# Five-node windows of a graph aggregation: three products per group instead of five, two groups per PSUM bank, later turns, and one block moved from gathered to dense

### What is the reference?

```python
def _gcn_conv(x, W, row, col, n_nodes):
    xl = x @ W.T
    deg = jax.ops.segment_sum(ones, col, num_segments=n_nodes)
    dis = jnp.where(deg > 0, deg ** (-0.5), 0.0)
    norm = dis[row] * dis[col]
    return jax.ops.segment_sum(xl[row] * norm[:, None], col, num_segments=n_nodes)

h = jax.nn.relu(_batchnorm(_gcn_conv(layernorm(x), W1, row, col, n), g1, b1))
h = _batchnorm(_gcn_conv(h, W2, row, col, n), g2, b2)
x = x + jax.nn.relu(h + layernorm(x))
x = x + ffn(layernorm(x))          # gelu(x W1 + b1), top-1 of 8 experts
```

### Which lines change?

- The first product of a group spans all 245 columns (its one-hot tile has zeros behind column 98), the second adds to columns 49 to 196 and the third to 147 to 245: three products with 490 columns in place of five with 343. The tile oh_k is laid out for this, and its zeros are written once.
- Two groups (30 nodes) share a bank. ScalarE unpacks both in one instruction: 5 units per block and not 9 groups; three banks hold six groups.
- VectorE's one-hot ring has 6 slots and not 4; that of the gathered rows 3 and not 4. Four of the first steps build 10 groups.
- The turns of the dense and the gathered block come together behind product 43 (before: behind 12 and 20), and ScalarE copies them out one step later. VectorE finishes both sums at spot 10 (before: 6 and 8). This holds for both aggregations.
- The first aggregation has 30 dense and 19 gathered blocks.

```diff
-SPOTS = (0, 1, 3, 4, 6, 7, 9, 10, 12)
-AHEAD = len(SPOTS)
-DENSE = (29, 30)
+SPOTS = (0, 1, 3, 4, 6, 7, 9, 10, 12, 13)
+AHEAD = GPB
+EXTRA = 4
+DENSE = (30, 30)
-OHR = 4
+OHR = 6
-GOR = 4
+GOR = 3
...
-    if n >= 3:
-        pe.wait_ge(a.s_adj, n - 2)
-    bank, made = m.ps[:, n % 3, :], 0
+    if opens and unit >= UNITS:
+        pe.wait_ge(a.s_adj, unit - UNITS + 1)
     for i in windows_of(g):
-        rows, keys, (c0, c1) = a.oh_r[:, n % OHR, i % ROLES, :], a.oh_k[:, n % OHR, i % ROLES, :], span(i)
-        if made > c0:
-            pe.matmul(bank[:, c0:made], rows, keys[:, 0:made - c0], start=False, stop=True)
-        last = pe.matmul(bank[:, made:c1], rows, keys[:, made - c0:c1 - c0], start=True, stop=i == windows_of(g)[-1])
-        made = c1
+        at, (c0, c1) = KEY_AT[i % ROLES], span(i) if i % ROLES else (0, KEYS)
+        col = g % UNIT * KEYS
+        last = pe.matmul(m.ps[:, unit % UNITS, col + c0:col + c1], a.oh_r[:, n % OHR, i % ROLES, :], a.oh_k[:, n % OHR, at:at + c1 - c0],
+                         start=opens and i == windows_of(g)[0], stop=closes and i == windows_of(g)[-1])
...
-                if g == 6 and 0 <= k - 2 < nd:
+                if g == 10 and 0 <= k - 2 < nd:
                     v_dense_out(dve, k - 2)
-                if g == 8:
                     for q in finished(k - 2):
                         v_gather_out(dve, q)
...
-                if c == 12 and i >= 1:
-                    turn_dense(pe, i - 1)
-                if c == 20:
-                    for g in finished(i - 1):
-                        turn_gather(pe, g, i)
+                if c == 43 and i >= 1:
+                    turn(pe, i - 1)
...
-                if g == 4 and 0 <= k - 2 < nd:
-                    a_out(act, p.dense[k - 2], 0, a.s_dtp, blk0 + k - 1, a.s_dout)
-                if g == 7:
-                    for q in finished(k - 2):
-                        a_out(act, q, C, a.s_gtp, gb0 + q + 1, a.s_gout)
+                if g == 4 and 0 <= k - 3 < nd:
+                    a_out(act, p.dense[k - 3], 0, a.s_dtp, blk0 + k - 2, a.s_dout)
+                    for q in finished(k - 3):
+                        a_out(act, q, C, a.s_dtp, blk0 + k - 2, a.s_gout)
```

More of the change, by code:

```diff
@@ L42 @@
 GPB = -(-NWIN // ROLES)
+UNIT = 2
+UPB = -(-GPB // UNIT)
+UNITS = 3
+KEY_AT = (0, KEYS, KEYS + 3 * NT)
+KEY_COLS = KEYS + 5 * NT
 STEPS = 14
-SPOTS = (0, 1, 3, 4, 6, 7, 9, 10, 12)
-AHEAD = len(SPOTS)
-DENSE = (29, 30)
+SPOTS = (0, 1, 3, 4, 6, 7, 9, 10, 12, 13)
+AHEAD = GPB
+EXTRA = 4
+DENSE = (30, 30)
 LAG = (3, 1)
@@ L61 @@
 GR = 6
-GOR = 4
+RING_AT = 5792
+GOR = 3
 XT = 16
@@ L289, in prepare @@
     assert take.next <= m.r2
-    take = Place(m, m.work)
+    take = Place(m, m.work - KI * NSB * 24)
     nodes, nodeh = take("nodes", [P, NT], F32), take("nodeh", [P, NT], F32)
@@ L308, in prepare @@
     shift, gain = take("t1_shift", [P, NT], F32), take("t1_gain", [P, NT], F32)
-    assert take.next <= m.work + 8192
+    assert take.next <= m.work + RING_AT
     S = m.short_sem
-    s_xd = S("a_xd")
+    s_xd, s_under = S("a_xd"), S("a_under")
     s_pad, s_dst, s_src, s_words, s_rows, s_kept = (S("a_" + n) for n in ("pad", "dst", "src", "words", "rows", "kept"))
@@ L554, in vector @@
         dve.memset(m.agg.oh_r[96:P, :, :, :], 1.0)
-        dve.memset(m.agg.oh_k[96:P, :, :, NT:], BASEONE)
-        dve.memset(m.agg.oh_k[96:P, :, 0, 0:NT], BASEONE)
-        dve.memset(m.agg.oh_k[96:P, :, 1:, 0:NT], 0.0)
+        dve.memset(m.agg.oh_k[96:P, :, 0:KEYS], BASEONE)
+        dve.memset(m.agg.oh_k[96:P, :, KEYS:], 0.0).then_inc(s_under, 1)
+        dve.wait_ge(s_under, 1)
+        dve.memset(m.agg.oh_k[0:P - 1, :, 2 * NT:KEYS], 0.0)
         dve.memset(ones16[:, :], 1.0)
@@ L777, in groups_of @@
         return range(0)
-    return range(min(GPB + AHEAD * step, GPB * NADJ), min(GPB + AHEAD * (step + 1), GPB * NADJ))
-PIECES = ((0, 30, 1), (30, 75, 4), (75, 105, 6), (105, P, GPB - 1))
+    start = lambda k: min(GPB + AHEAD * k + min(k, EXTRA), GPB * NADJ)
+    return range(start(step), start(step + 1))
+PIECES = ((0, 30, 0), (30, 60, 1), (60, 90, 2), (90, P, UPB - 1))
 NPIECE = len(PIECES)
@@ L788 @@
 assert all(groups_of(i).stop <= GPB * (PLACE[i] + 3) for i in range(DENSE[0]))
+assert all(len(groups_of(i)) <= len(SPOTS) for i in range(DENSE[0]))
 def window(w):
@@ L805, in aggregate_tensors @@
     take = Place(m, m.work)
-    m.oh_g, m.tmp_d = take("oh_g", [P, GOR, BT, P], F16), take("tmp_d", [P, 2, C], F32)
+    m.oh_g, tmp_d2 = take("oh_g", [P, GOR, BT, P], F16), take("tmp_d2", [P, 2, C], F32)
     x_at = take.next
-    a.oh_r, a.oh_k = take("oh_r", [P, OHR, ROLES, P], F16), take("oh_k", [P, OHR, ROLES, 3 * NT], F16)
+    m.tmp_d = (m.at("tmp_d1", m.work - KI * NSB * 24, [P, 2, C], F32), tmp_d2)
+    take = Place(m, m.work + RING_AT)
+    a.oh_r, a.oh_k = take("oh_r", [P, OHR, ROLES, P], F16), take("oh_k", [P, OHR, KEY_COLS], F16)
     take = Place(m, m.r5 + PARTR * 2048)
@@ L817, in aggregate_tensors @@
     a.first, a.sel, a.pick = take("x_first", [P, NT], F32), take("x_sel", [P, NT], F32), take("x_pick", [P, NT], F32)
-    a.tmp = m.tmp_d
     assert take.next <= m.r5 + PACK * WJ * WP * 4
@@ L832, in aggregate_tensors @@
     a.s_goh, a.s_gused = S("agg_goh"), S("agg_gused")
-    a.s_ghi, a.s_gev, a.s_gtp, a.s_gout = S("agg_ghi"), S("agg_gev"), S("agg_gtp"), S("agg_gout")
+    a.s_ghi, a.s_gev, a.s_gout = S("agg_ghi"), S("agg_gev"), S("agg_gout")
     a.x_chain, a.x_at, a.x_idx, a.x_gat = S("agg_x_chain"), S("agg_x_at"), S("agg_x_idx"), S("agg_x_gat")
@@ L977, in one_hots, with unit_of @@
         dve.tensor_scalar(a.oh_r[some, n % OHR, i % ROLES, :], m.iota_r[some, :], m.keyrem[some, 1, j, w:w + 1], None, ALU.is_equal)
-        last = dve.tensor_scalar(a.oh_k[some, n % OHR, i % ROLES, 0:c1 - c0], m.iota_k[some, c0:c1], m.keyrem[some, 0, j, w:w + 1],
+        at = KEY_AT[i % ROLES]
+        last = dve.tensor_scalar(a.oh_k[some, n % OHR, at:at + c1 - c0], m.iota_k[some, c0:c1], m.keyrem[some, 0, j, w:w + 1],
                                  m.keyrem[some, 2, j, w:w + 1], ALU.is_equal, ALU.mult)
     last.then_inc(a.s_oh, 1)
+def unit_of(n):
+    q, g = divmod(n, GPB)
+    return UPB * q + g // UNIT, g % UNIT == 0, g % UNIT == UNIT - 1 or g == GPB - 1
 def build_group(pe, m, n):
     a, g = m.agg, n % GPB
+    unit, opens, closes = unit_of(n)
     pe.wait_ge(a.s_oh, n + 1)
-    if n >= 3:
-        pe.wait_ge(a.s_adj, n - 2)
-    bank, made = m.ps[:, n % 3, :], 0
+    if opens and unit >= UNITS:
+        pe.wait_ge(a.s_adj, unit - UNITS + 1)
     for i in windows_of(g):
-        rows, keys, (c0, c1) = a.oh_r[:, n % OHR, i % ROLES, :], a.oh_k[:, n % OHR, i % ROLES, :], span(i)
-        if made > c0:
-            pe.matmul(bank[:, c0:made], rows, keys[:, 0:made - c0], start=False, stop=True)
-        last = pe.matmul(bank[:, made:c1], rows, keys[:, made - c0:c1 - c0], start=True, stop=i == windows_of(g)[-1])
-        made = c1
+        at, (c0, c1) = KEY_AT[i % ROLES], span(i) if i % ROLES else (0, KEYS)
+        col = g % UNIT * KEYS
+        last = pe.matmul(m.ps[:, unit % UNITS, col + c0:col + c1], a.oh_r[:, n % OHR, i % ROLES, :], a.oh_k[:, n % OHR, at:at + c1 - c0],
+                         start=opens and i == windows_of(g)[0], stop=closes and i == windows_of(g)[-1])
     last.then_inc(a.s_build, 1)
@@ L1002, in keep_built @@
     q, g = divmod(n, GPB)
-    if g == 0 and q >= 3:
+    unit, _, closes = unit_of(n)
+    if not closes:
+        return
+    g0 = g - g % UNIT
+    if g0 == 0 and q >= 3:
         act.wait_ge(a.s_kept[q % 3], 16 * NPIECE * (q // 3))
     act.wait_ge(a.s_build, n + 1)
-    counts = m.ps[:, n % 3, 0:KEYS].bitcast(U8).rearrange("r (g c k) -> r g k c", c=NT, k=4)
-    d0 = ROLES * WIN * g
-    whole, rest = divmod(min(ROLES * WIN, P - d0), PACK)
+    d0 = ROLES * WIN * g0
+    nodes = min(UNIT * ROLES * WIN, P - d0)
+    whole, rest = divmod(nodes, PACK)
+    counts = m.ps[:, unit % UNITS, 0:UNIT * KEYS].bitcast(U8).rearrange("r (g c k) -> r g k c", c=NT, k=4)
     to = lambda at, wide, k: m.adj[:, q % 3, d0 + at:d0 + at + wide * k, :].rearrange("r (g k) c -> r g k c", k=k)
@@ L1019, in self_loops @@
     d0, d1, last = PIECES[piece]
-    dve.wait_ge(a.s_adj, GPB * q + last + 1)
+    dve.wait_ge(a.s_adj, UPB * q + last + 1)
     diag = m.adj[:, q % 3, d0:d1, ORDER[q]]
@@ L1027, in loops_after @@
     q, g = divmod(n, GPB)
[L1028 to L1033, removed]
+    if g in (1, 3) and q > 1:
+        self_loops(dve, m, q - 1, 2 + (1, 3).index(g))
+    if g in (5, 7):
+        self_loops(dve, m, q, (5, 7).index(g))
 def aggregate(nc, m, args, second, table, agg, dis, lead=None):
     a = m.agg
+    tmp_d = m.tmp_d[second]
     p = Plan(second)
@@ L1087, in v_dense_out @@
         dve.wait_ge(a.s_dhi, blk0 + i + 1)
-        dve.scalar_tensor_tensor(m.tmp_d[:, i % 2, :], m.ps[:, 3 + i % 2, 0:C], dis[:, b:b + 1], m.tmp_d[:, i % 2, :],
```

(37 more changed lines are left out.)

### Where does the old version spend its time?

The page is one execution under the profiler, slowest core; times in us unless marked ns, Lnnn a source line. Parts: engine busy times, 40 slices in busy tenths (PEclk is TensorE's granted clock), DMA queues, the critical chain, the costliest instruction groups (busy, mean ns, idle before and its releaser), DMA issues. The chain is left out here.

```text
span 1907.0 us, 34432 instructions
## 1 busy us (share of the span) xinstructions
PE 1557.8 (82%) x10941; PEld 1058.3 (55%) x10942; DVE 1104.1 (58%) x3885; ACT 824.5 (43%) x1557; POOL 984.3 (52%) x1085
## 2 busy tenths in 40 slices
PE   7344989878988899897588888888977998958998
PEld 7322545444544459795255545454555665536776
DVE  8664767756766666673022333333247676767775
ACT  5432434333433345573123332222138776745665
POOL 2433566656666600155566666666312455555776
PEclk9566999989999999899699999899989999978999
DMA  9253455545555530046577888788558733349993
GB/s 330 54 196 104 162 161 182 164 156 163 174 170 160 164 111 11 0 163 203 166 243 251 287 284 292 265 281 268 181 157 282 267 140 140 138 179 240 276 282 88
DMA packets 206713, 359.14 MB, mean 188 GB/s; under 512 B 30484, under 2 KB 132959, under 8 KB 206312
## 3 DMA queue, kind: packets, MB, share of 16 engines
q1 hardware_dynamic: 154072, 223.72, 35.8%
q0 software_dynamic: 44432, 126.17, 21.1%
q10 hardware_dynamic: 8064, 7.46, 1.8%
HBM read 228.46 MB, written 129.72 MB: 188 GB/s over the span
## 5 line engine op out<-in xcount | busy, mean ns | idle before, releaser
L1335 POOL DMA_INDIRECT grows<-table_dram,gsrc x663 | 643.4, 971 | 432.1 <-issue 188.6
L1267 PE MATMUL ps<-table,adj 128*128 128x512 f16 x2891 | 747.2, 397 | 47.4 <-issue 42.6
L1267 PEld LDWEIGHTS ps<-table,adj 128*128 128x128 f16 x2891 | 392.0, 144 | 257.2 <-issue 95.3
L977 DVE TENSOR_SCALAR oh_r<-iota_r,keyrem 127x128 f16<-127x128 f16 x780 | 206.5, 268 | 135.6 <-PE ps L994 68.5
L1010 ACT ACTIVATE adj<-ps 128x735 f16<-128x735 uint8 (+1 forms) x270 | 190.1, 749 | 205.7 <-PE ps L994 133.4
L978 DVE TENSOR_SCALAR oh_k<-iota_k,keyrem 127x98 f16<-127x98 f16 (+1 forms) x780 | 251.1, 325 | 0.0
L1088 DVE SCALAR_TENSOR_TENSOR tmp_d<-ps,roots,tmp_d 128x256 f32<-128x256 f32 x30 | 14.5, 484 | 294.5 <-ACT tmp_d L1294 201.9
L1216 PE MATMUL ps<-grows,oh_g 128*128 128x512 f16 x663 | 165.1, 384 | 0.9 <-DMA grows<-table_dram,gsrc 0.9
L994 PE MATMUL ps<-oh_k,oh_r 128*128 128x98 f16 x780 | 91.3, 203 | 85.9 <-issue 33.5
L2557 PE MATMUL ps<-wd,h_hi 128*128 x896 | 152.0, 275 | 10.7 <-DVE h_lo L2604 10.7
L994 PEld LDWEIGHTS ps<-oh_k,oh_r 128*128 128x128 f16 x780 | 71.9, 101 | 124.4 <-issue 75.9
(11 more groups left out here) (419 smaller groups left out, 2985.5 us busy)
## 6 DMA issues: line engine op xcount, KB each, us to landing
kept<-sorted_h SPq DMA_DIRECT2D x224, 128.0 KB
adj_dram<-adj SPq DMA_DIRECT2D x60, 367.5 KB
adj<-adj_dram SPq DMA_DIRECT2D x56, 367.5 KB
adj_dram<-adj SPq DMA_DIRECT2D x30, 551.2 KB
cv_raw<-fwd SPq DMA_DIRECT2D x64, 256.0 KB
adj<-adj_dram SPq DMA_DIRECT2D x28, 551.2 KB
table_dram<-table SPq DMA_DIRECT2D x13, 896.0 KB, 4.1
grows<-table_dram,gsrc POOLq DMA_INDIRECT x663
```

What stands on the lines that cost most here:

```text
L977: dve.tensor_scalar(a.oh_r[some, n % OHR, i % ROLES, :], m.iota_r[some, :], m.keyrem[some, 1, j, w:w + 1], None, ALU.is_equal)
L1267: last = pe.matmul(acc, adj[:, :, c], table[:, c, :], start=c == 0, stop=c == NT - 1)
L1335: pool.indirect_dma_start(m.grows[:, n % GR, j, :], None, m.table_dram, bass.IndirectOffsetOnAxis(ap=m.gsrc[:, g, part * BT + j:part * BT ...
```

### How long did it take before?

| | before |
|---|---|
| time, us | 1639.76 (1639.61 to 1640.67) |
| span of the profiled execution, us | 1907.0 |
| busy in the span: TensorE, VectorE, ScalarE, GpSimd | 82%, 58%, 43%, 52% |
| busy from 550 to 600 us (first aggregation), us of 50: TensorE, VectorE, ScalarE, GpSimd | 45.26, 38.58, 19.60, 32.60 |
| busy from 1200 to 1250 us (second aggregation), us of 50: TensorE, VectorE, ScalarE, GpSimd | 44.93, 19.62, 11.65, 33.05 |
| first and last start of the dense products (L1267), us | 118.0, 1397.1 |
| first and last start of the building products (L994), us | 92.9, 704.6 |

### What did the forecast say?

TensorE was taken to bound both aggregations. From 1639.8 us, 17 us of added work, less 30 us of waits in the first aggregation and 1 us in the second, gave 1626 us, 8 times in 10 between 1609 and 1643 us.

### Faster or slower?

The edit cost 2.0% of the run time.

The kernel after takes 1673.88 us (median of 4, 1669.92 to 1676.22), the kernel before 1639.72 us (median of 4). The ratio is 1.0204, with a 95% interval of 1.0189 to 1.0218: 34 us slower.

The account below looks back on a forecast made before the run.

Parts of the forecast that it names:

- In the first aggregation TensorE stands 0.90 us for the turn, 1.0 to 1.5 us of each step is waiting, and about 30 us of it goes away.: First aggregation, 29 steps: a later turn, six groups in the banks and a deeper one-hot ring remove waits, about 30 us.
- The added columns cost 10 us and the moved block 6.7.: First aggregation, TensorE: 0.04 us more in each of 270 groups, and one block made dense; together 17 us lost.
- In the second aggregation the gain is 1 us.: Second aggregation: turn waits of 40.4 us in 15 places put down to the long profiled execution; only 1 us counted.
- ScalarE's fewer instructions are off the path.: ScalarE's instructions: having fewer of them was claimed to lie off the critical path, with no term in the sum.
- The way to a loss: VectorE's one-hots set the step's length: 17 us added against 10 saved, about 1647 us; chance of slower 0.14.

### Why was the prediction wrong?

Forecast was 1626 us, a gain of 14; measured were 1673.88 us, a loss of 34.

**Main cause.** Two losses of about equal size. In the second aggregation the later turn (the transposes of a finished block) let ScalarE convert the expert weights well before VectorE came to its own part of the conversion, so that VectorE's six operations no longer waited for ScalarE between them; GpSimd's gathers beside them were held up (one took 3.25 us instead of 0.95), and GpSimd, which issues them one behind the other, bounds this stage. With the early turn put back there alone the kernel took 1655.79 us, 18 us less; with VectorE's part of the conversion cut short and the late turn kept, it took 1656.67 us, and the gathers were busy 314.0 us and not 330.0. In the first aggregation TensorE, busy 448.5 of 450 us before, got more to do: with five products per group again the kernel took 5.9 us less and this aggregation was 8.1 us shorter, with one dense block less 4.6 us and 6.5. With all three undone the kernel took 1642.44 us, 1.0003 of the time before (0.9994 to 1.0013).

**In the first aggregation TensorE stands 0.90 us for the turn, 1.0 to 1.5 us of each step is waiting, and about 30 us of it goes away.** This step failed, and with it the sign. The waits were in the profiled execution only, which was 267 us longer than the timed ones. A second profile of the same kernel, 1638.3 us long, shows no wait of TensorE from 200 to 550 us. There was nothing to gain. The prediction's own figures hinted at it: it worked out 15.1 us of work for a step and read 16.67, and in the second profile a step takes 15.4 us (447.7 us for 29 blocks); and the waits that it had read over 450 us came to 22.5 us (14.5 for the turn, 8.0 for the unpacking), not 30. It had put the long waits of the second aggregation down to that execution, and kept the short ones of the first, from the same trace.

**The added columns cost 10 us and the moved block 6.7.** Nearly right in size: alone, undone, they shortened the first aggregation by 8.1 and 6.5 us in the trace, and after the whole change it is 14.2 us longer, against the 17 forecast. The two prices of a group were both too low: it was put at 0.17 us with five products and 0.206 with three, and the distances of the starts, less four dense products, give 0.21 and 0.24. The difference came out at 0.03 us instead of 0.04 because both were off by about the same, which is luck in part.

**In the second aggregation the gain is 1 us.** This failed too, by 15 us: this aggregation became 14.3 us longer. That the waits for the turn there belonged to the long execution was right (the second profile has one, of 1.1 us), but TensorE was taken for the bound of the stage. GpSimd, with a gather every 1.26 us, needs 323 x 1.26 = 407 us of the 425.5, and the change moved what runs beside it. GpSimd (busy 33.05 of 50 us in the long trace) looked as if it had slack, since its 0.30 us between two gathers is not counted as busy.

**ScalarE's fewer instructions are off the path.** Right: 20 us less busy in the unpacking, and its waiting for TensorE grew from 123.3 to 245.7 us there.

**The way to a loss was seen for another reason**: VectorE's one-hot tiles as the next limit of the first aggregation, 1647 us. After the change TensorE waited for none of them from 112 to 560 us, and stayed the limit.

On the mechanism, this is what the runs show. VectorE's runs of six operations have two inputs in SBUF each. After the change 14 gathers start inside such a run: ten end 0.85 to 0.86 us behind the run, and four, which started 0.29 to 0.60 us into it, take 1.01 to 1.10 us and end inside. Before the change 20 start inside one, and none takes over 1.22 us. With the operations cut to one column no gather of the stage takes over 1.42 us. The Trainium skill (SBUF — State Buffer, "SBUF: two separate sides") says that VectorE and GpSimd share a port pair as an exclusive lock, which the first to start holds for its whole instruction, also where VectorE's has two inputs in SBUF and GpSimd's reads SBUF. The trace agrees in kind, with 3.25 us; but the gather waited through six instructions of 0.4 us each, not one. The Trainium skill (the same page, "Who interferes with whom") has two-input operations contend with GpSimd's reads only; here they delay indirect gathers, which take their row indices from a tile in SBUF. That it is the port pair is not shown by a run. Why nearly the same six operations (2.46 us after, 2.47 to 2.52 with the early turn) let the gathers through when each pair starts just behind ScalarE's is not shown either: no run here changed VectorE's waiting alone, and four gathers got through after the change as well.

### What carries over to other kernels?

Compare the span of a profiled execution with the timed ones before any wait in it is counted: a wait that a second profile does not show can't be won back. Where GpSimd issues indirect DMAs back to back, add the time between two of them to its busy time, and look at what VectorE runs beside it: moving a wait of VectorE or ScalarE can lengthen the gathers though neither does more work. Where TensorE is the limit, merging short products by widening them with zeros must save more than the added columns cost: here 147 more columns outweighed two products fewer, by 0.03 us a group.

### What did the runs show of the hardware?

- An indirect gather of 128 rows is issued in 0.95 us, every 1.26 us (1006.60 to 1007.86); beside six VectorE operations with two SBUF inputs that waited for nothing it took up to 3.26 us, and 0.95 to 1.23 us beside the same six when each pair came just behind ScalarE's.
- VectorE's fp16 one-hots did not hold it up: the gather at 1000.53 us had them beside it from 1000.92 and took 0.95 us, and the 15 gathers of the second aggregation that had only these beside them took 0.95 to 1.01 us.
- At full clock products of 98, 49, 98, 49 and 49 columns add 0.21 us between dense products (1.07 us less four times 0.215), and 245, 147 and 98 columns 0.24 us: 147 more columns for 0.03 us, half of their price of 0.06 us at 0.42 ns a column. An estimate from these: each product saved is worth some 0.015 us, or about 36 columns.
- After standing idle for 4.00 us TensorE was granted 0.50 of its clock (1.2 GHz) for the next 2.5 us, so six products of 512 columns took 2.54 us and not 1.29.
